# Edge stage of a graph-attention layer: split queries stored ahead, 32-row expansion, pick matrices with kept zeros, GpSimd only gathers

### Which function is being tuned?

```python
q = (h @ Wq).reshape(n, H, DK)
k = (h @ Wk).reshape(n, H, DK)
v = (h @ Wv).reshape(n, H, DK)
e = jnp.einsum('ehd,ehd->eh', k[src], q[dst]) / np.sqrt(DK).astype(np.float32)
m = jax.ops.segment_max(e, dst, num_segments=n)
ex = jnp.exp(e - m[dst])
z = jax.ops.segment_sum(ex, dst, num_segments=n)
attn = ex / z[dst]
a = jax.ops.segment_sum(attn[:, :, None] * v[src], dst, num_segments=n)
a = a.reshape(n, DM)
o = a @ Wo
x = _layernorm(h + o, ln1_g, ln1_b)
f = jax.nn.relu(x @ W1 + b1) @ W2 + b2
y = _layernorm(x + f, ln2_g, ln2_b)
return _layernorm(h + y)        # h is the input x
```

### Which lines change?

- Queries: the projection stage also stores `q_pairs`, 4 KB a node, with the rounded part and the rest side by side (one more ScalarE copy, VectorE operation and store for each of the 49 node tiles). The edge stage gathers these 4 KB rows and splits nothing.
- Expansion: two neighbouring tiles need only 32 of the group's 128 runs, so the products use 32 rows of `expand` and `q_pair`. The 0/1 matrix is made by one VectorE comparison from keys that a DMA repeats over the partitions; the two `spread_keys` products and four ScalarE passes go. Three banks take the expanded queries instead of two. Tiles are taken in the order 0, 2, 4, 6, 1, 3, 5, 7.
- Pick matrices: two, cleared once; for each group only the 16 columns of each tile are rewritten (128 elements a partition for 1,024), and the copy `runs_g` goes.
- Denominators and maxima: one product `cross` of 128 by 128 for a group, a VectorE mask and one product of 16 columns, for 8 products of 16 columns.
- GpSimd gathers only; the indices are copied by ScalarE. The values are weighed on ScalarE (6 tiles) and VectorE (2).

```diff
                         sp.wait_ge(q_ready, t + 1)
                         sp.dma_start(q_rows[rows_at(t), :], q_out[par][:, :]).then_inc(q_stored[par], 16)
                         sp.wait_ge(k_ready, t + 1)
                         sp.wait_ge(v_ready, t + 1)
                         sp.dma_start(kv_rows[rows_at(t), :], kv_out[par][:, :]).then_inc(kv_stored[par], 16)
+                        sp.wait_ge(q_rest_ready, t + 1)
+                        sp.dma_start(q_pairs[rows_at(t), :], q_split[par][:, :].bitcast(f32)).then_inc(pair_stored[par], 16)
...
-                            pe.wait_ge(q_ready, t - 1)
+                            pe.wait_ge(q_rest_ready, t - 1)
                             pe.wait_ge(k_ready, t - 1)
                             pe.wait_ge(v_ready, t - 1)
...
+                        act.wait_ge(q_ready, t + 1)
+                        if late:
+                            act.wait_ge(pair_stored[par], 8 * nth(t, par) - 16)
+                        act.activation(q_split[par][:, 0:DM], q_out[par][:, :], ACT.Copy).then_inc(q_high_ready, 1)
...
+                    def rest_queries(t, par):
+                        v.wait_ge(q_high_ready, t + 1)
+                        if not isinstance(t, int) or t >= 2:
+                            v.wait_ge(pair_stored[par], 8 * nth(t, par) - 16)
+                        v.scalar_tensor_tensor(out=q_split[par][:, DM:2 * DM], in0=bank[2 + 3 * par][:, :],
+                                               scalar=1.0 / DK ** 0.5, in1=q_split[par][:, 0:DM].bitcast(f32),
+                                               op0=ALU.mult, op1=ALU.subtract).then_inc(q_rest_ready, 1)
...
-                    chain(v.tensor_copy(run_nodes[:, :], bank[1][:, 0:GROUPS]))
+                    chain(v.tensor_copy(group_nodes[:, :, GT], bank[1][:, 0:GROUPS]))
+                    chain(v.tensor_copy(group_nodes[:, :, 0:GT], edge_nodes[:, :, 0].rearrange("p (g t) -> p g t", t=GT)))
+                    chain(v.tensor_reduce(out=column_of[:, :], in_=ident[:, :].rearrange("p (t c) -> p c t", c=FEW), axis=AX.X,
+                                          op=ALU.add))
...
-            q_f = three("q_f", [P, DM])
-            q_g = three("q_g", [P, 2 * DM], f32r)
-            key_row = three("key_row", [1, GT * P], bf16)
-            idx = three("idx", [P, GT, 1], i32)
-            q_idx = three("q_idx", [P, 1], i32)
-            away = [sb(f"away{h}", [P, GT // 2 * P], bf16, st) for h in range(2)]
-            expand = [[sb(f"expand{i}_{h}", [P, GT // 2 * P], f32r, st) for h in range(2)] for i in range(NSLOT)]
+            q_pair = three("q_pair", [P, 2 * DM], f32r)
+            key_b = three("key_b", [P, 2 * P], bf16)
+            idx = three("idx", [P, GT + 1], i32)
+            expand = three("expand", [P, 2 * P], f32r)
...
-            runs_g = three("runs_g", [P, GT, 2])
...
-            pick = three("pick", [P, GT, P])
-            wv = [sb(f"wv{j}", [P, DM], f32, st) for j in range(GT)]
+            zm_own = sb("zm_own", [P, P], f32, st)
+            pick = [sb(f"pick{h}", [P, GT, P], f32, st) for h in range(2)]
+            wv = [sb(f"wv{n}", [P, DM], f32, st) for n in range(GT)]
             part_sb = three("part_sb", [P, W])
-            KEY, TURNS, EXPANDED, SUMS, SMALL = bank[0], bank[1], bank[2:4], bank[4:6], bank[6:8]
-
...
+            CROSS, TURNS, EXPANDED, SUMS, SMALL = bank[0], bank[1], (bank[2], bank[3], bank[6]), bank[4:6], bank[7]
+            NX = len(EXPANDED)
...
-            ACT_TILES, POOL_TILES, DVE_TILES = (0, 2, 4, 6), (1, 3, 5), (7,)
+            ORDER = tuple(range(0, GT, 2)) + tuple(range(1, GT, 2))
+            DVE_TURNS, ACT_TURNS = (0, 1), (2, 3, 4, 5, 6, 7)
+            ND, NA = len(DVE_TURNS), len(ACT_TURNS)
...
+            def own_columns(picks):
+
+                return bass.AP(tensor=picks, offset=0, ap=[[GT * P, P], [P + FEW, GT], [1, FEW]])
+
+            def window(j):
+
+                return slice(j // 2 * 2 * FEW, (j // 2 + 1) * 2 * FEW)
...
                         if a.past(NSLOT):
-                            sp.wait_ge(key_spread, a.s * 2 - 2 * (NSLOT - 1))
-                        sp.dma_start(key_row[a.slot][:, :], key_rows[ds(a.tiles(0), GT), :].rearrange(
-                            "t e -> (t e)").unsqueeze(0)).then_inc(key_in[a.slot], 16)
+                            sp.wait_ge(expand_ready, a.s - (NSLOT - 1))
+                        sp.dma_start(key_b[a.slot][:, :], key_rows[ds(a.tiles(0), GT), :].rearrange(
+                            "(i h) e -> i (h e)", h=2).unsqueeze(1).to_broadcast([GT // 2, 2 * FEW, 2 * P])).then_inc(
+                                key_in[a.slot], 16)
...
                     def gather_queries(a, top):
+                        g.wait_ge(idx_ready, a.s + 1)
+                        g.sem_inc(issue, 1)
                         if a.past(NSLOT):
-                            g.wait_ge(prod_done, a.tiles(-(NSLOT - 1) * GT))
-                            g.wait_ge(q_split, a.s - (NSLOT - 1))
+                            g.wait_ge(expanded, a.tiles(-(NSLOT - 1) * GT))
                             g.sem_inc(issue, 1)
-                        g.tensor_copy(q_idx[a.slot][:, :], run_nodes[:, ds(a.s, 1)]).then_inc(idx_ready, 1)
-                        g.tensor_copy(idx[a.slot][:, :, :], edge_nodes[:, ds(a.tiles(0), GT), 0:1]).then_inc(idx_ready, 1)
-                        g.wait_ge(idx_ready, a.s * 2 + 2)
-                        g.sem_inc(issue, 1)
-                        g.indirect_dma_start(out=q_f[a.slot][:, :], out_offset=None,
-                                             in_=q_rows[:, :],
-                                             in_offset=bass.IndirectOffsetOnAxis(ap=q_idx[a.slot][:, 0:1], axis=0),
+                        g.indirect_dma_start(out=q_pair[a.slot][:, :].bitcast(f32), out_offset=None,
+                                             in_=q_pairs[:, :],
+                                             in_offset=bass.IndirectOffsetOnAxis(ap=idx[a.slot][:, GT:GT + 1], axis=0),
                                              bounds_check=top, oob_is_err=False).then_inc(q_in[a.slot], 16)
...
-                    def gather(a, j, top):
+                    def gather(a, n, top):
+
                         if a.past(NSLOT):
-                            g.wait_ge(sums_done, a.tiles(j + 1 - NSLOT * GT))
-                            g.sem_inc(issue, 1)
-                        g.indirect_dma_start(out=kv[a.slot][:, j, :], out_offset=None, in_=kv_rows[:, :],
-                                             in_offset=bass.IndirectOffsetOnAxis(ap=idx[a.slot][:, j, 0:1], axis=0),
-                                             bounds_check=top, oob_is_err=False).then_inc(kv_in[a.slot][j], 16)
-
-                    def weigh(b, j):
-                        g.wait_ge(z_ready, b.s + 1)
-                        if b.past(1):
-                            g.wait_ge(sums_done, b.tiles(j + 1 - GT))
-                        g.tensor_tensor(out=heads(wv[j][:, :]), in0=heads(kv[b.slot][:, j, DM:2 * DM]),
-                                        in1=zm[b.slot][:, j, 0:H].unsqueeze(2).to_broadcast([P, H, DK]),
-                                        op=ALU.mult).then_inc(wv_pool, 1)
+                            past = a.s - (NSLOT - 1)
+                            if n == 0:
+                                g.wait_ge(prod_done, past * GT)
+                                g.sem_inc(issue, 1)
+                                g.wait_ge(wv_dve, past * ND)
+                                g.sem_inc(issue, 1)
+                            if n in ACT_TURNS and ACT_TURNS.index(n) % 2 == 0:
+                                g.wait_ge(wv_act, past * NA - NA + (ACT_TURNS.index(n) + 2))
+                                g.sem_inc(issue, 1)
+                        g.indirect_dma_start(out=kv[a.slot][:, n, :], out_offset=None, in_=kv_rows[:, :],
+                                             in_offset=bass.IndirectOffsetOnAxis(ap=idx[a.slot][:, ORDER[n]:ORDER[n] + 1], axis=0),
+                                             bounds_check=top, oob_is_err=False).then_inc(kv_in[a.slot][n], 16)
 
                     def step(i, k, top):
-                        a, b = Group(i, k, 1), Group(i, k, -1)
+                        a = Group(i, k, 1)
                         if a.exists:
                             gather_queries(a, top)
-                        plan = (0, 1, 2, 3, "w1", 4, "w3", 5, 6, "w5", 7)
-                        for p in plan:
-                            if isinstance(p, int):
-                                if a.exists:
-                                    gather(a, p, top)
-                            elif b.exists:
-                                weigh(b, int(p[1]))
+                            for n in range(GT):
+                                gather(a, n, top)
...
                         for n in range(NSLOT):
-                            g.memset(q_f[n][:, :], 0.0).then_inc(q_clear, 1)
```

(228 more changed lines are left out.)

67 lines of the change are left out of this document (35 added, 32 removed).

### Where does the old version spend its time?

How to read it: one execution, slowest core, us unless ns; L and a number is a source line. 1 busy time by engine, 2 the same in 40 slices (tenths; PEclk the granted TensorE clock), 3 DMA queues, 4 the chain that set the end, 5 groups by cost and what they waited for, 6 DMA issues and landing times. The chain is left out here.

```text
span 2911.6 us, 44997 instructions
## 1 busy us (share of the span) xinstructions
PE 2484.3 (85%) x9333; PEld 1531.6 (53%) x9333; DVE 2467.2 (85%) x4881; ACT 1535.9 (53%) x4794; POOL 1962.9 (67%) x2132
## 2 busy tenths in 40 slices
PE   3999997888989989889989899888888558877776
PEld 2888885445555555555555555555555334444443
DVE  6997775888988899889889988998898468888897
ACT  1222222666767667667667776776777013333333
POOL 2111112888888888888888888888886058888886
PEclk9999998899999899999999998999999579999998
DMA  5333333888888888888888888888886233333332
GB/s 144 123 134 128 130 130 133 291 276 275 282 281 282 278 278 279 275 281 282 278 275 281 280 285 277 277 282 279 283 279 208 75 110 128 122 115 128 115 122 80
DMA packets 221821, 623.12 MB, mean 214 GB/s; under 512 B 31048, under 2 KB 47605, under 8 KB 221693
## 3 DMA queue, kind: packets, MB, share of 16 engines
q0 software_dynamic: 138768, 484.59, 50.9%
q1 hardware_dynamic: 82925, 137.36, 14.0%
HBM read 549.16 MB, written 85.79 MB: 218 GB/s over the span
## 5 line engine op out<-in xcount | busy, mean ns | idle before, releaser
L940 POOL DMA_INDIRECT kv<-kv_rows,idx x840 | 955.5, 1137 | 214.1 <-issue 198.8
L1093 PE MATMUL bank<-wv,pick 128*128 128x512 f32 x1680 | 936.3, 643 | 15.3 <-POOL wv L948 15.3
L1003 ACT ACTIVATE wv<-kv,zm 128x64 f32<-128x64 f32 x3360 | 833.8, 336 | 10.9
L1129 DVE TENSOR_TENSOR prod<-kv,bank 128x512 f32<-128x512 f32 x840 | 569.4, 678 | 152.0 <-PE bank L1066 105.8
L1141 DVE TENSOR_REDUCE score<-prod 128x8 f32<-128x512 f32 x840 | 564.6, 672 | 22.6 <-issue 22.6
L1095 PEld LDWEIGHTS bank<-zm,pick 128*128 128x128 f32 x1680 | 334.8, 199 | 435.2 <-issue 435.2
L1064 PE MATMUL bank<-q_g,expand 128*128 128x512 f32 x840 | 420.5, 501 | 79.3 <-DVE q_g L1134 53.0
L982 ACT ACTIVATE away<-bank,minus_p 128x512 bf16<-128x512 f32 x210 | 142.8, 680 | 500.8 <-PE bank L1053 500.7
L1093 PEld LDWEIGHTS bank<-wv,pick 128*128 128x128 f32 x1680 | 300.1, 199 | 97.4 <-issue 27.7
L948 POOL TENSOR_TENSOR wv<-kv,zm 128x512 f32<-128x512 f32 x315 | 338.5, 1075 | 18.1 <-ACT zm L1024 10.3
L1066 PE MATMUL bank<-q_g,expand 128*128 128x512 f32 x840 | 347.6, 414 | 0.0
(11 more groups left out here) (222 smaller groups left out, 3897.4 us busy)
## 6 DMA issues: line engine op xcount, KB each, us to landing
parts<-part_sb SPq DMA_DIRECT2D x105, 264.0 KB, 5.3
kv_rows<-kv_out SPq DMA_DIRECT2D x49, 512.0 KB, 2.9
kv<-kv_rows,idx POOLq DMA_INDIRECT x840, 5.6
xt<-in_x_dram SPq DMA_DIRECT2D x49, 256.0 KB, 3.2
q_rows<-q_out SPq DMA_DIRECT2D x49, 256.0 KB, 2.0
x_one<-in_x_dram SPq DMA_DIRECT2D x49, 256.0 KB, 2.8
x_two<-in_x_dram SPq DMA_DIRECT2D x49, 256.0 KB, 3.9
out_dram<-o_sb SPq DMA_DIRECT2D x49, 256.0 KB, 2.1
```

The source lines that it names most:

```text
L940: g.indirect_dma_start(out=kv[a.slot][:, j, :], out_offset=None, in_=kv_rows[:, :], in_offset=bass.IndirectOffsetOnAxis(ap=idx[a.slot][:, ...
L1003: last = act.activation(wv[j][:, cols], kv[b.slot][:, j, DM + h * DK:DM + (h + 1) * DK], ACT.Copy, scale=zm[b.slot][:, j, h:h + 1])
L1093: pe.matmul(SUMS[b.half][:, :], pick[b.slot][:, j, :], wv[j][:, :], start=j == 0, stop=j == GT - 1).then_inc(sums_done, 1)
L1129: v.tensor_tensor(out=prod[(c.slot * GT + j) % 3][:, :], in0=kv[c.slot][:, j, 0:DM], in1=EXPANDED[j % 2][:, :], op=ALU.mult).then_inc(prod ...
```

### How fast was the old version?

| | |
|---|---|
| time, median of 3 (lowest to highest) | 2949.67 us (2943.94 to 2959.01) |
| profiled execution: time, span | 2913.34 us, 2911.6 us |
| busy share of the span | PE 85%, PEld 53%, DVE 85%, ACT 53%, POOL 67% |
| mean granted TensorE clock | 0.936 |
| HBM | 549.16 MB read, 85.79 MB written, 218 GB/s over the span |

### What was expected?

Compute would allow 14 to 15 us a step, so the DMA engines bind at 15.2 us, taken as 15.7 with gaps. 2950 - 110 (edge stage) + 5 (projection stage) = 2845 us, range 2760 to 2915.

### Did it help?

Run time went up by 1.9%.

| | before | after |
|---|---|---|
| median of 10 executions (lowest to highest) | 2928.11 us (2904.41 to 2959.01) | 2971.50 us (2966.09 to 2979.79) |
| ratio, 95% interval | | 1.0194 [1.0158, 1.0231] |
| profiled execution | 2913.34 us | 3015.66 us |
| busy share PE / DVE / ACT / POOL | 85 / 85 / 53 / 67% | 85 / 77 / 55 / 50% |
| mean granted TensorE clock of the profiled execution | 0.936 | 0.891 |

The change makes the kernel 1.9% slower, where 3.6% faster was forecast. Executions come in two kinds, some 40 us apart, by a last stage of 664 to 666 or of 704 to 709 us behind the last exponentials in the profiles; the profiled one of the changed kernel has the longer last stage, and every ratio here is taken from the faster executions, so it is not the quotient of two medians.

A forecast was written before the change was run, and what follows sets the result against it.

The forecast's parts named there:

- TensorE's work: Edge stage: eight 16-column products (2.4 us) and the key products go, two small ones come; about 2.5 us a step less.
- The price of the products of 16 columns: Edge stage, TensorE: removing eight 16-column products was taken to save 60.1 us / 25 = 2.4 us a step.
- The bound by the DMA engines: Edge stage: DMA engines bind, 4.98 MB a step at 328 GB/s taking 15.2 us, with gaps 15.7.
- The rival named in the prediction: Edge-stage gathers: 279 GB/s is all they sustain, 17.8 us a step, about 3065 us; chance of slower 0.08.
- the 1.7 us forecast: Edge stage, VectorE: picks, split and copy go, comparison, mask and second weighing come; 1.7 us less in total.
- The second weighing: Edge stage, VectorE: one more weighing a step, priced like the split at 1.2 us at most.
- its lower bound: Whole kernel: 2760 us, if weighing on VectorE gets cheaper once GpSimd computes nothing and gathers pack tighter.
- ScalarE stayed below the step: Edge stage: ScalarE's weighing grows from 7.9 to 11.9 us, some 13 us with the rest, still below the step.
- The projections: Projection stage: bound by TensorE, so the extra store and operations mostly hide; 5 us added.

### Why was the prediction wrong?

**The step that failed: TensorE's work.** A step is the work of one group of 8 tiles. The prediction took 2.5 us a step off TensorE and then let the DMA engines set the step. TensorE's busy time did not fall: 15.3 us a step after, 14.9 before. The main cause of the measured slowdown is the cut of the expansion products from 128 to 32 rows. With 128 rows put back and nothing else changed, the changed kernel took 2681.73 us instead of 2971.50; with 32 rows alone put into the kernel before, it rose by 6.5% [5.6%, 7.4%], to 3104.86 us. The prediction put this cut at nothing and gave no reason; it costs 2.9 us of TensorE's busy time a step, 15.3 against 12.4 with 128 rows. The kernel with 128 rows leaves out the zeros that would keep the queries of other tiles out of its expanded queries, so its scores are wrong; those of the kernel with 64 rows are too, and it gained nothing, so the wrong values are not what made the other fast.

**How few rows cost.** In two ways, by the traces. First, products of 32 and of 128 rows don't follow each other as closely as products of 128 rows do. The weight load of the next product is not issued behind the running one, and a sum with an expansion takes 1.71 us from start to start instead of 1.32. The Trainium skill says in "TensorEngine Tiling (Array Packing)", Key Properties, that "Changing tiling mode (not just tile) drains the TensorE". By that rule this is what alternating would do, and the traces agree: the gap appears at a change of 32 to 128 rows and of 64 to 128, while two expansions of 32 rows from neighbouring windows started 6 to 7 ns apart. Second, the granted clock: 0.90 with 32 or 64 rows, 1.00 with 128, 0.77 in the kernel before with 32. The changed kernel spent 373 us of its edge stage at half clock, the one with 128 rows 8 us. A pause of TensorE does not explain it: with 128 rows TensorE was busy only 1.85 of 3.44 us at the same place in a step, for 2.04, and the clock stayed at 1.00. Nor does the number of alternations: with it halved, and the 32-row products in longer runs, the clock fell from 0.90 to 0.70. Why products of few rows bring the clock down stays open.

How the 17.08 - 14.30 = 2.78 us of a step divide between gaps and clock stays open too. If half clock cost half of its time, the 3.5 us more of it a step would be worth 1.75 us, as an estimate, and the gaps the other 1.0 us. But in the kernel with half the alternations the half-clock time grew by another 6.6 us a step, which would be 3.3 us, and its step was 0.08 us shorter; half of 1.0 us can't pay for that. So either the gaps are worth more, or TensorE's time at half clock is not all on the path.

**The price of the products of 16 columns.** The prediction took 60.1 us of busy time in the stretch, 2.4 us a step, as what their removal gives. That is 0.30 us each, and a product's busy time overlaps the next one's. By the starts it is 0.21 us: a sum, an expansion and such a product took 1.53 us in the kernel before, a sum and an expansion alone 1.32 us with 128 rows. With each issued twice, the further one took 0.22 us. That makes 1.7 to 1.8 us a step. With 128 rows TensorE's busy time did fall by the forecast 2.5 us, 14.9 to 12.4, but partly by luck: the clock also rose from 0.94 to 1.00, which the prediction had not counted. And these products were nearly free in time: with each issued twice the kernel before was only 0.66% [0.46%, 0.86%] slower, and its granted clock rose from 0.94 to 0.99. Their removal is not what lowered the clock of the changed kernel, for with 128 rows it is 1.00 without them.

**The bound by the DMA engines.** The prediction put the floor at 15.2 us a step, for 4.98 MB at 328 GB/s, which it had from 279 GB/s at a share of 0.85. The changed kernel was held by something else: its DMA share was 0.81. With 128 rows the step was 14.30 us at 339 GB/s and a share of 0.94, so the floor was set too high by at least 0.9 us. Both of its terms were off: a step moves 4.85 MB (143.40 MB in 423 us at 14.30 us a step), and 339 GB/s at a share of 0.94 would be 361 GB/s at full business. The rival named in the prediction, that 279 GB/s is all that these gathers sustain, is ruled out by the same number.

**What held.** VectorE lost more than the 1.7 us forecast, 14.9 to 12.6 us a step. The second weighing was priced at 1.2 us, but two now take 2 x 673 ns where one took 1246 ns. The reason is GpSimd: in the kernel before, the 39 of 105 weighings on VectorE beside which GpSimd ran no tensor operation took 679 ns in the mean, the other 66 took 1543 ns. The prediction had named this as a way to its lower bound. ScalarE stayed below the step. The projections cost 8 us more, for 5 forecast. All of that together, without the cut to 32 rows, is worth 7.8% [7.6%, 8.0%] over the kernel before: more than the 3.6% forecast for the whole change. A kernel with right scores would have to make the zeros of the other rows as well, and what that costs was not measured.

**What the order of operations holds.** In the changed kernel VectorE and TensorE wait for each other in a loop: the transpose of the scores stands behind the last sum. With both transposes issued earlier the fastest steps came down to 15.5 us, but others rose to 20 us, the granted clock fell to 0.83, and the kernel took 3084.20 us. Whether the earlier transposes help at 128 rows was not tried.

### What carries over to other kernels?

Don't count fewer rows as less work on TensorE: among full-height products the second product of an expansion took as long with 32 rows as with 128 (389 and 395 ns in the mean), and with products of 32 or 64 rows there were gaps around them and a lower granted clock. Price a matmul by the whole cycle from start to start, with it and without it (0.21 us here), and neither by its busy time (0.30 us) nor by its distance to the next one (0.14 us). And read the granted clock with every comparison, together with the step: the clock went from 0.90 to 0.70 once without a longer step.

### What did the runs show of the hardware that was not expected?

- The height of the products moves the granted clock, at nearly the same busy share and with the same pause in each step: TensorE was busy 0.87 of 300 us with 128 rows at a clock of 1.00, and 0.90 with 64 rows at 0.90. The Trainium skill, in "TensorE: Matmul & The Clock Gate", Part 1, has the gate follow how busy the engine has been; here the kernel with the larger busy share had the lower clock (in part because work at half clock takes longer), so the row count has to be read beside the busy share.
- 64 rows are as dear as 32: 2968.54 and 2971.50 us.
- Added work can pay for itself in part: eight more products a step, 1.8 us of TensorE by their starts at full clock, cost 0.15 us of the step.
- A VectorE operation on two SBUF operands of 128 by 512 takes 679 ns beside an idle or gathering GpSimd and 1543 ns in the mean where a tensor operation of GpSimd overlaps it.
- With 128 rows and GpSimd only gathering, all transfers together ran at 339 GB/s at a share of 0.94. A gather took 992 ns to issue in the changed kernel, for 1133 before.
